# Two weight buffers instead of three in the projection, output and feed-forward stages of an RWKV block with a mixture of experts

### Which function is being tuned?

```python
# x: (2, 8192, 1024) f32
xn = _layernorm(x)
s  = rwkv_block(xn)          # below, D = 1024, F = 4096
g  = _silu(moe(xn))
x  = x + s * g

# rwkv_block(x)
xn = layer_norm(x, ln1_w, ln1_b); lx = time_shift(xn)
k = (xn*time_mix_k + lx*(1-time_mix_k)) @ w_key
v = (xn*time_mix_v + lx*(1-time_mix_v)) @ w_value
r = (xn*time_mix_r + lx*(1-time_mix_r)) @ w_recept
out = wkv(exp(time_decay), time_first, k, v)      # recurrence over T
x = x + out * sigmoid(r) @ w_output
xn2 = layer_norm(x, ln2_w, ln2_b); lx2 = time_shift(xn2)
fk = (xn2*f_time_mix_k + lx2*(1-f_time_mix_k)) @ f_w_key      # D x 4096
fr = (xn2*f_time_mix_r + lx2*(1-f_time_mix_r)) @ f_w_recept
vk = square(relu(fk)) @ f_w_value                             # 4096 x D
x = x + sigmoid(fr) * vk

# moe(xn): router over 8 experts, top 2, capacity; hidden 2048
hidden = silu(xf @ w_gate.T)
y = sum over e of combine[:, e] * (hidden @ w_down[e].T)
```

### Which lines change?

The slot index is taken modulo 2 instead of 3 in stages B, O and F, for every block; the code that handles slot 2 stays but isn't reached there. Stage M still uses three slots.

```diff
     def stageB(b):
         rng = (384, 512) if b == 0 else (0, 512)
         wA = [("v", mark["pf_evac"])]
-        nsl = 3 if b >= 1 else 2
+        nsl = 2
         mix_into_B(6, 0, BLK, wextra=wA + now("t"))
...
         for ci in range(NCH):
-            sl = wcnt2[0] % (3 if b >= 1 else 2)
+            sl = wcnt2[0] % 2
             wcnt2[0] += 1
             wb_ap = wbuf2[sl] if sl < 2 else absF[:, D:2 * D]
...
         for ci in range(NCH):
-            sl = wcnt2[0] % 3
+            sl = wcnt2[0] % 2
             wcnt2[0] += 1
...
             def emit_fk(co):
-                sl = wcnt[0] % 3
+                sl = wcnt[0] % 2
                 wcnt[0] += 1
                 wb_ap = wbufB[sl] if sl < 2 else C_B[:, 0:2 * D]
...
-                sl2 = wcnt2[0] % 3
+                sl2 = wcnt2[0] % 2
                 wcnt2[0] += 1
                 wb2_ap = wbuf2B[sl2] if sl2 < 2 else C_B[:, 2 * D:4 * D]
```

### What did one profiled run look like?

How to read it: one execution, slowest core, us unless ns; L and a number is a source line. 1 busy time by engine, 2 the same in 40 slices (tenths; PEclk the granted TensorE clock), 3 DMA queues, 4 the chain that set the end, 5 groups by cost and what they waited for, 6 DMA issues and landing times.

```text
span 9963.2 us, 84970 instructions; the slowest of 8 cores (9819.0 to 9963.2 us)
## 1 busy us (share of the span) xinstructions
PE 6900.6 (69%) x31572; PEld 3920.3 (39%) x31572; DVE 1905.2 (19%) x3205; ACT 1162.6 (12%) x2430; POOL 769.4 (8%) x1261
## 2 busy tenths in 40 slices
PE   4444465655787887657759794658697956696979
PEld 3444455322453443224434342235444422363434
DVE  1221212324211101141110102321101023211010
ACT  2222211011111001001110001011100010111000
POOL 3222200000000000000000000000000000000000
PEclk9999999777898998778879897879898978798989
DMA  6776630211454555114436461125364621263645
GB/s 195 218 222 211 217 98 0 66 42 36 123 165 129 179 157 160 42 35 116 125 86 201 138 201 60 44 78 156 104 197 140 200 64 43 87 179 115 200 134 187
DMA packets 647785, 1282.99 MB, mean 129 GB/s; under 512 B 43211, under 2 KB 377292, under 8 KB 647380
## 3 DMA queue, kind: packets, MB, share of 16 engines
q0 software_dynamic: 154384, 550.06, 18.1%
q1 hardware_dynamic: 256708, 379.33, 12.3%
q10 hardware_dynamic: 236288, 348.17, 11.8%
HBM read 1159.95 MB, written 117.44 MB: 128 GB/s over the span
## 4 chain that ended last, share of the span: by engine, by line
PE 54%; DMA 20%; DVE 13%; ACT 7%; issue 4%; POOL 1%; DVEq 1%; ACTq 0%; SPq 0%; POOLq 0%
PE P_E L1175 6%; PE P_F L1175 6%; PE P_A L674 5%; PE P_B L674 4%; DMA rxt<-xall 4%; DMA C_k<-fwvalHL 3%; PE P_A L1175 3%; PE P_D L1175 3%; PE P_B L1175 3%; PE P_C L1175 3%; PE P_A L945 3%; PE P_E L989 3%; PE P_F L989 2%; PE P_A L1123 2%; DMA absF<-wgateHL 2%
## 5 line engine op out<-in xcount | busy, mean ns | idle before, releaser
L1175 PE MATMUL P_E<-wbuf,C_k 128*128 128x512 bf16 x2064 | 501.4, 379 | 8.6 <-DMA wbuf<-wdownHL 6.8
L333 PE MATMUL P_F<-idn_sb,rxt 128*128 128x128 f32 x512 | 124.2, 424 | 550.9 <-DMA rxt<-xall 550.9
L1175 PE MATMUL P_F<-wbuf,C_k 128*128 128x512 bf16 x2064 | 501.6, 379 | 0.0
L674 PE MATMUL P_A<-B_mix,wbuf 128*128 128x512 f32 (+1 forms) x704 | 314.2, 605 | 219.3 <-DVE B_mix L653 145.0
L311 DVE TENSOR_TENSOR absF<-D_v,absF 128x1024 bf16<-128x1024 f32 x208 | 254.9, 1226 | 925.5 <-ACT absF L308 919.5
L1166 POOL DMA_DIRECT2D wbuf<-wdownHL x344 | 182.3, 530 | 2567.1 <-PE P_F L1175 1351.6
L1212 ACT ACTIVATE sgx<-B_mix 128x1024 f32<-128x1024 f32 x16 | 16.9, 1056 | 2755.9 <-DVE B_mix L1204 2722.3
L333 PEld LDWEIGHTS P_F<-idn_sb,rxt 128*128 128x128 f32 x512 | 100.4, 223 | 555.0 <-issue 555.0
L945 PE MATMUL P_A<-absF,wbuf 128*128 128x256 bf16 x2040 | 248.0, 280 | 90.8 <-DVE absF L918 90.8
L1175 PEld LDWEIGHTS P_E<-wbuf,C_k 128*128 128x128 bf16 x2064 | 197.0, 98 | 263.5 <-issue 42.0
L1175 PEld LDWEIGHTS P_F<-wbuf,C_k 128*128 128x128 bf16 x2064 | 202.0, 98 | 243.5
(11 more groups left out here) (352 smaller groups left out, 10274.6 us busy)
## 6 DMA issues: line engine op xcount, KB each, us to landing
wbuf<-wdownHL SPq DMA_DIRECT2D x344, 512.0 KB, 4.4
wbuf<-wdownHL POOLq DMA_DIRECT2D x344, 512.0 KB, 3.9
absF<-wdownHL ACTq DMA_DIRECT2D x336, 512.0 KB, 4.4
D_v<-wdownT POOLq DMA_DIRECT2D x128, 512.0 KB, 6.9
wdownHL<-absF POOLq DMA_DIRECT2D x256, 256.0 KB, 5.1
wbuf<-fwkeyHL POOLq DMA_DIRECT2D x86, 512.0 KB, 5.4
wbuf<-fwvalHL POOLq DMA_DIRECT2D x86, 512.0 KB, 4.2
wbuf<-fwkeyHL SPq DMA_DIRECT2D x85, 512.0 KB, 5.4
```

The source lines that it names most:

```text
L333: on("tensor", lambda e, c=c, db=db, PT=PT: e.matmul(PT[:, c * 128:(c + 1) * 128], rxt[db][:, c * 128:(c + 1) * 128], idn[:], is_transpose ...
L674: on("tensor", lambda e, ci=ci, co=co, wb_ap=wb_ap, pa=pa, w=w: e.matmul(pa[:, 0:w], wb_ap[:, ci * 128:(ci + 1) * 128], B_mix[:, ci * BLK ...
L1175: on("tensor", lambda e, jl=jl, half=half, p=p, wb_ap=wb_ap, mo=mo, ho=ho, wo=wo: e.matmul(dslice(p, jl, half), C_B[:, ho + mo * 256 + jl ...
```

### How long did it take before?

| | |
|---|---|
| runs of before | 10784.12 and 9877.99 us, median 10331.06 |
| the profiled execution | 9964.99 us; span of its slowest core 9963.2 us |
| the cores' spans | 9819.0 to 9963.2 us |
| TensorE matmul busy | 6900.6 us, 69% of the span |
| VectorE, ScalarE, GpSimd busy | 19%, 12%, 8% |
| mean granted TensorE clock | 0.889 of full speed |
| HBM traffic | mean 129 GB/s |
| the chain that ended last | TensorE 54%, DMA 20%, VectorE 13%, ScalarE 7% |

### What did the forecast say?

TensorE was taken to set the pace, idling for the third slot's late loads. 449 us of waits + 50 of slow running - 70 of new waits, about 430 us off some 9,900, gave 9,470 us, range 9,330 to 9,700.

### Faster or slower?

New time over old: 0.9532, so faster.

The two-slot kernel takes 9428.16 us in the median of 11 runs, the kernel before 9955.91 in that of 10. Some executions here have a lower TensorE clock on one or both dies and take longer, the first profile of the new kernel among them (0.80 to 0.82), so ratios are of the executions without it. That ratio is 0.9532, 95% interval [0.9514, 0.955]: 4.7% faster, some 463 us of 9,880.

A forecast was written before the change was run, and what follows sets the result against it.

The forecast's parts named there:

- The mechanism: Third weight slot: ScalarE issues its loads in program order behind its evacuation or cast, so they start late and TensorE idles.
- What bounds the stages, and that TensorE's waits on the third slot lie on the path: Where the change acts, TensorE sets the pace; its 449 us of waits for third-slot loads are all on the path.
- 449 us of waits go: 267.6 us of waits on C_k loads (feed-forward) and 181.2 us on absF loads (projections) vanish with the third slot.
- 50 us for TensorE running slow after a wait: Slow matmuls behind such waits, in the feed-forward chain and projection chunks, vanish too: another 50 us gained.
- 70 us of new waits: Two slots leave loads less time, 6.88 us in projections and 7.9 us in feed-forward: 70 us lost to new waits.
- The rival that two queues can't hold the rate: Feed-forward stage: each of 256 steps becomes queue-bound at 9.6 us, kernel ends near 10,200 us; chance of slower 0.03.

### Why was the prediction right, and which terms were off?

The main cause of the gain: in the projections, the output projection and the feed-forward stage every third weight load was issued by ScalarE, which reached it only after its own evacuation or cast, so that TensorE stood idle for the load. Leaving ScalarE as the issuer of all three-slot loads and only moving them earlier in its program gave the same gain, 9449.5 us against 9428.16 for the change itself (before: 9955.91). The third buffer was harmless: with SyncE issuing its loads, the waits on it in the projections and the feed-forward stage vanished as well, and the cores at a granted clock of 0.89 to 0.90 took 9365 to 9404 us, against 9813 to 9885 before at 0.88 to 0.89.

The forecast was 9,470 us in a range of 9,330 to 9,700, and 9428.16 was measured. The mechanism was right. The terms of the sum were not, and they offset each other. Point by point:

- *What bounds the stages, and that TensorE's waits on the third slot lie on the path.* It held. The projections and the feed-forward products became 546 us shorter on the profiled core 4, nearly all of the 558 us by which its span fell, and 439 us on core 6, whose span fell by 438.
- *449 us of waits go.* Too high, for two reasons. It was read from core 4, the slowest, on which the feed-forward products of block 1 took 514 us (403 to 413 on six of the others); core 6 had 382 us of these waits, 67 less. And 44.5 us of it only changed their name: three of the waits put down to C_k loads, 26.64, 13.91 and 14.41 us on core 4, stood at the start of a half block, where TensorE must wait for VectorE's split anyway, and that row grew from 90.8 to 135.3 us. A wait is booked on whatever came last, and taking it away uncovers the one just below.
- *50 us for TensorE running slow after a wait.* Too small. What is left of the shortening when the waits are taken off is TensorE's own slower work: on core 6 439 us less 334 of waits (382 before, less 3.8 left and 44.5 renamed), about 105; on core 4 546 less 396, about 150. In the projections of one block its busy time fell from 188.39 to 169.84 us as the granted clock rose from 0.83 to 0.91; the chunk behind a 6.21 us wait took 9.96 us, a chunk without one 6.88. The clock has two levels, 1.2 and 2.4 GHz; 24 matmuls of the first feed-forward product took 5.28 us behind a wait of 8.67 us and 2.63 where TensorE had not waited. The Trainium skill, TensorE: Matmul & The Clock Gate, "HAM oscillation — how this bites in real kernels", describes waits for DMA that put TensorE back to the lower clock group after group. The trace agrees: the clock was 0.83 with such waits in the projections and 0.91 without.
- *70 us of new waits, as two slots leave less time.* Too large: 8.7 us on core 4 and 3.8 on core 6, all in the feed-forward stage, none in the projections. The rival that two queues can't hold the rate, with 9.6 us a step and about 10,200 us, fell: a step took 5.4 us at 190 GB/s. Its price was wrong in itself. It charged a queue with both loads of a step, 5.4 + 4.2 us, but with two queues such a pair falls to one queue only every second step (each queue carried 32 loads of either product in the 64 steps of a block), which makes 4.8 us a step even if its loads never overlapped. The Trainium skill, DMA: Bandwidth & Descriptors, "Issuing engines are not separate DMA queues", says that the transfers of all issuing engines run on the same 16 DMA engines. If so, one issuer less need not take bandwidth away, and the trace agrees: the DMA share of the stage was 0.67 with two and 0.53 with three.

On core 6 the errors nearly cancel: waits too high by 111, slow running too low by 55, new waits too high by 66, which turns the 430 us forecast into about the 438 measured. That the total came so close to the timed gain of 463 us is therefore luck in part.

The long block 1 of the profiled run of before, with landing times of 9.3 to 9.7 us for the loads of SyncE and for one of ScalarE's two, came on cores 4 and 5 alone. With two slots in the projections only it came again, 509 us, on cores 2 and 3. In the profiles of the two-slot kernel, of two slots in the feed-forward products only, and of the two three-slot kernels whose loads came early, those products of block 1 took 343 to 348 us on every core. What makes the loads land so late isn't settled.

Each part alone gave about half: two slots in the projections only a ratio of 0.977 (interval 0.959 to 0.995), in the two feed-forward products only 0.978.

### What carries over to other kernels?

A buffer is worth only as much as the engine that issues its loads is free: look at the issue time of a load against the instruction ahead of it on the same engine, and compare slots by who issues, before counting slots. Where an engine with work of its own must issue, put the load ahead of the instruction that waits for TensorE. In pricing a wait, subtract the wait that lies just beneath it, and add the slow matmuls behind it. Read the waits on a second core too: the slowest core of one execution can hold a stretch that the others don't have. In this kernel TensorE still waits 308 us in the two-slot profile for the third slot of the experts' stage, whose loads ScalarE issues (318 us before); no run moved them.

### What was not expected of the hardware?

- The slow running behind waits was worth about a third of the waits themselves, 105 us against 334 on core 6. It grew with the number of waits: with two slots and ScalarE issuing every second projection load, 60 waits of 6.9 us came with a granted clock of 0.77 in stage B of block 2 (0.91 with SyncE issuing), and the stages B became 560 us longer, 144 more than the 416 us of waits.
- The landing time of the same load differed between kernels: the second product's load on ScalarE's queue took 4.9 us in the median with three slots and 3.9 us with two. That fewer loads were under way at the time may be the reason; no run shows it.
